# A new order for the set-up and the projection groups of an adaptive-layernorm transformer block, with every FFN weight split read from PSUM

**Profiler page.** One profiled execution on the slowest core, in us unless ns is written; L12 is line 12 of the kernel. 1 busy time (PEld: TensorE's weight loads), 2 busy tenths in 40 slices (PEclk: granted clock), 3 DMA queues, 4 the chain that ended last, 5 costly groups with the idle time before them and its releaser, 6 DMA issues. The chain is left out here.

```text
span 900.2 us, 13984 instructions
## 1 busy us (share of the span) xinstructions
PE 874.9 (97%) x4138; PEld 720.9 (80%) x4138; DVE 766.4 (85%) x1025; ACT 689.8 (77%) x1661; POOL 540.8 (60%) x460
## 2 busy tenths in 40 slices
PE   5999999999999999999999999999999999998998
PEld 5778888888888878788888888888888777778887
DVE  5899898888888988988898889888888998986755
ACT  3788888888888888888888887888888888733432
POOL 2566765765585657565747565755666584952222
PEclk9999999999999999999999999999999999999999
DMA  9010001000100001000100010001000000000001
GB/s 285 13 49 11 1 1 36 13 1 1 35 12 0 0 5 42 0 0 1 47 0 0 1 47 0 0 1 35 12 0 0 1 1 0 1 1 7 24 19 47
DMA packets 18568, 16.99 MB, mean 19 GB/s; under 512 B 3536, under 2 KB 17744, under 8 KB 18512
## 3 DMA queue, kind: packets, MB, share of 16 engines
q1 hardware_dynamic: 18512, 16.40, 6.0%
HBM read 14.30 MB, written 2.10 MB: 18 GB/s over the span
## 5 line engine op out<-in xcount | busy, mean ns | idle before, releaser
L778 PE MATMUL score<-qk 128*128 128x512 f32 x1536 | 402.4, 397 | 5.1 <-POOL qk L403 2.8
L1099 DVE TENSOR_REDUCE nmax<-score 128x1 f32<-128x1024 f32 x256 | 311.8, 1218 | 81.4 <-PE score L778 78.6
L778 PEld LDWEIGHTS score<-qk 128*128 128x128 f32 x1536 | 280.0, 188 | 68.7 <-ACT prob L636 7.8
L636 ACT ACTIVATE prob<-score,nmax 128x1024 f32<-128x1024 f32 x256 | 283.6, 1108 | 44.7 <-DVE nmax L1099 44.1
L1110 DVE SCALAR_TENSOR_TENSOR psumw<-prob,rz,psumw 128x1024 f32<-128x1024 f32 x224 | 314.6, 1405 | 0.2
L403 POOL TENSOR_TENSOR qk<-praw,qk 128x512 fp32r<-128x512 f32 x124 | 195.2, 1575 | 190.9 <-ACT qk L537 190.9
L415 POOL TENSOR_TENSOR attn<-attn,ysc 128x256 f32<-128x256 f32 x248 | 241.9, 978 | 63.2 <-ACT ysc L564 53.5
L534 ACT ACTIVATE praw<-proj 128x512 f32<-128x512 f32 x126 | 75.6, 600 | 63.9 <-PE proj L747 62.3
L564 ACT ACTIVATE ysc<-ybank,colsum 128x256 f32<-128x256 f32 x242 | 100.3, 468 | 14.1 <-POOL attn L415 7.9
L747 PE MATMUL proj<-hTh,wqkh 128*128 128x512 f32 x252 | 99.4, 394 | 0.2 <-ACT praw L534 0.2
L747 PE MATMUL proj<-hTh,wqkl 128*128 128x512 f32 x252 | 98.8, 392 | 0.0
(11 more groups left out here) (167 smaller groups left out, 1059.3 us busy)
## 6 DMA issues: line engine op xcount, KB each, us to landing
wraw<-in_L_attn_w_qkv SPq DMA_DIRECT2D x24, 256.0 KB, 3.0
x<-in_L_attn_x SPq DMA_DIRECT2D x4, 512.0 KB, 7.4
woraw<-in_L_attn_w_o SPq DMA_DIRECT2D x8, 256.0 KB, 2.7
out<-attn SPq DMA_DIRECT2D x16, 128.0 KB, 1.7
prob<-in_L_wmod SPq DMA_DIRECT2D x2, 512.0 KB, 6.4
wdraw<-in_L_ffn_wq_down SPq DMA_DIRECT2D x1, 704.0 KB, 4.6
attn<-in_L_ffn_wq_gate SPq DMA_DIRECT2D x1, 640.0 KB, 8.7
attn<-in_L_ffn_wq_up SPq DMA_DIRECT2D x1, 640.0 KB, 5.9
```

Of the source, the lines that this page charges most:

```text
L636: nc.scalar.activation(prob[:, t % 4, :], score[t % 2][:, :, :], ACT.Exp, bias=nmax[:, t % 4:t % 4 + 1], scale=1.0, accum_out=zsum[:, t % ...
L778: last = nc.tensor.matmul(score[buf][:, h, :], st[:, tile], mov[:, h * BANK:(h + 1) * BANK], start=n == 0, stop=n == 2)
L1099: nc.vector.tensor_reduce(nmax[:, t % 4:t % 4 + 1], score[t % 2][:, :, :], AX.XY, ALU.max, negate=True).then_inc(max_done, 1)
```

**Starting point.**

| | before |
|---|---|
| median of 3 runs | 901.4 us (900.98 to 903.65) |
| profiled execution | 902.04 us, span 900.2 us |
| granted TensorE clock | 0.998 of full speed |
| TensorE (PE) busy | 874.9 us, 97% |
| VectorE (DVE) busy | 766.4 us, 85% |
| ScalarE (ACT) busy | 689.8 us, 77% |
| GpSimd (POOL) busy | 540.8 us, 60% |

**Reference program.**

```
mod = (silu(c) @ wmod)  ->  sa, ca, ga, sb, cb, gb      # one row per batch
ga = (2*(ga >= 0) - 1) * max(|ga|, 0.25);  gb likewise
h  = layernorm(x) * (1 + ca) + sa                       # x: (2, 1024, 256) f32
q, k, v = split(h @ w_qkv)                              # 16 heads x 128
x  = x + ga * (softmax(q k^T / sqrt(128)) v @ w_o)
h  = layernorm(x) * (1 + cb) + sb
W  = (wq - 128) * scale[:, None]                        # gate, up, down
x  = x + gb * ((silu(h Wgate^T) * (h Wup^T)) Wdown^T)
```

**Patch.**

- The set-up is put in order of need. The loads go c, modulation matrix for attention, x block 0 in two halves, query and key weights, the other x blocks, value weights, modulation matrix for the FFN. Block 0 is normalised right after its statistics, and the first query group is projected before block 1 is transposed.
- GpSimd normalises blocks 2 and 3 and makes their high and low parts, which VectorE and ScalarE did; for blocks 0 and 1 VectorE makes the high part as a copy, where ScalarE computed it a second time. The transposes of block 2 move into step 0 and the FFN modulation (TensorE and VectorE) into step 9. An activation in the set-up asks for the exponential's table.
- A unit's groups are projected in the order queries 0, keys 0, keys 1, queries 1, and the scores begin after three low parts; the fourth is waited for at the unit's fifth tile. This holds for every unit of every pair.
- The conversion of the FFN weights is spread over the steps 0 to 9, and the six gate and up banks are split like the others, by ScalarE and VectorE from PSUM.
- In step 20 of all pairs but the last ScalarE's scaling of output tiles goes behind the exponential.

```diff
+        ORDER = (0, 2, 3, 1)
...
-        FFN_AT = dict(enumerate((4, 6, 7, 9, 11, 12, 14, 16, 22, 24)))
+        FFN_AT = dict(enumerate((6, 7, 8, 10, 11, 12, 14, 16, 22, 24)))
...
-        HT_AT = {2: 0, 3: 1}
+        XNT_AT = {0: (2, (0, 1)), 1: (3, (0,)), 2: (3, (1,))}
+        HT_AT = {1: (2, 0), 2: (2, 1), 3: (3, 0), 4: (3, 1)}
+
+        MOD_AT = 9
+        T_FIRST = 7
+        CONV_AT = {0: (0, 1), 1: (2, 3), 4: (4,), 5: (5, 6, 7), 6: (8, 9), 7: (10,), 8: (11,), 9: (12,)}
+
+        BEHIND = YSUM[1] + 1
...
+        def ffn_psum(k):
+
+            return ybank[k % 2] if k < FFN_Y else misc
...
-            load_x(0)
             with nc.allow_non_contiguous_dma(reason="a few hundred words, once"):
                 for c in range(DC):
                     sp.dma_start(cT[:, c, :], c_d[:, c * P:(c + 1) * P].rearrange("b p -> p b"))\
                       .then_inc(c_in, 16)
-            load_wmod(0, 2, wmod_in[0])
+            load_wmod(0)
+            load_x(0, 2)
+            load_x(0, 2, 2, x_in0b)
+            for w in range(2):
+                load_first(w, wqkv_in)
             load_x(1)
-            load_qkv(0)
-            load_wmod(3, 2, wmod_in[1])
             load_x(2)
             load_x(3)
+            load_first(2, wv_in)
+            load_wmod(1)
...
+            def normalise(n):
+
+                pool.wait_ge(rstd_done, n + 1)
+                if n == 2:
+
+                    pool.wait_ge(xnT_mm, n * DC)
+                for t in range(TB):
+                    tt = n * TB + t
+                    nc.gpsimd.tensor_scalar(xn_of(0, n)[:, t, :], x[:, tt, :], mv[:, tt, 0:1],
+                                            rstd[:, tt:tt + 1], ALU.add, ALU.mult).then_inc(xn_done, 1)
+
             rstd_block(0, 0)
+
+            pool.wait_ge(xn_done, TB)
+            split_wqk(0, 0)
             rstd_block(0, 1)
-            for a in range(2):
-                split_wqk(0, a)
-            rstd_block(0, 2)
-            rstd_block(0, 3)
+            pool.wait_ge(xn_done, 2 * TB)
+            split_wqk(0, 1)
+            for n in (2, 3):
+                rstd_block(0, n)
...
+            def split_hT(n, c):
+
+                cols = slice(n * BANK, (n + 1) * BANK)
+                i = n * DC + c
+                pool.wait_ge(hT_raw, i + 1)
+                nc.gpsimd.tensor_copy(hTh[:, c, cols], htmp[0][:, i % 2, :]).then_inc(hT_hi, 1)
+                pool.wait_ge(hT_hi, i + 1)
+                nc.gpsimd.tensor_tensor(hTl[:, c, cols], htmp[0][:, i % 2, :], f32(hTh[:, c, cols]),
+                                        ALU.subtract).then_inc(hT_lo, 1)
...
+                    if first and t in HT_AT:
+                        split_hT(*HT_AT[t])
...
+                    if first and t in CONV_AT:
+                        for s in CONV_AT[t]:
+                            convert(s)
...
 
...
-                                                bias=modc[:, 2 * m, c, b:b + 1],
-                                                scale=modc[:, 2 * m + 1, c, b:b + 1])
-                last.then_inc(hT_hi, 1)
-
-            def proj_out(n, par, g, bank=proj):
-
-                w, blk = g // 2, g % 2
+                last = nc.scalar.activation(htmp[m][:, i % 2, :], xnT_bank(m, n, c), ACT.Identity,
+                                            bias=modc[:, 2 * m, c, b:b + 1],
+                                            scale=modc[:, 2 * m + 1, c, b:b + 1])
+                last.then_inc(hT_raw, 1)
+                if m == 0:
+                    return
+                nc.scalar.activation(hTh[:, c, cols], xnT_bank(m, n, c), ACT.Identity,
+                                     bias=modc[:, 2 * m, c, b:b + 1],
...
-                hT_blocks(0, n)
-            for g in range(4):
-                proj_out(g, 0, g, (proj, misc)[g % 2])
-            hT_blocks(0, 2)
+            split_wqk(0, 0)
+            hT_blocks(0, 0)
+            split_wqk(0, 1)
+            for n in range(4):
+                if n == 1:
+                    hT_blocks(0, 1)
+                proj_out(n, 0, n, (proj, misc)[n % 2])
...
+                        hT_block(0, *HT_AT[t])
...
-                        nc.scalar.activation(hi, misc[0:rows, 0:cols], ACT.Copy).then_inc(ffnw_hi, 1)
-                    elif first and t - 1 in FFN_OF:
-                        k = FFN_OF[t - 1]
-                        rows, cols, hi, _ = ffn_views(ffn_banks[k])
-                        raw = ffnraw[0:rows, k % 2, 0:cols]
-                        act.wait_ge(ffnw_mm, k + 1)
-
-                        if k >= 2:
-                            act.wait_ge(ffnw_lo, k - 1)
-                        nc.scalar.activation(raw, ybank[k % 2][0:rows, 0:cols], ACT.Copy)\
-                          .then_inc(ffnw_read, 1)
-                        act.wait_ge(ffnw_read, k + 1)
-                        nc.scalar.activation(hi, raw, ACT.Copy).then_inc(ffnw_hi, 1)
...
+                    if last or t != BEHIND:
+                        scale_tiles(p, t, first, last)
...
+                    if not last and t == BEHIND:
+                        scale_tiles(p, t, first, last)
...
 
                 pe.wait_ge(wmod_in[m], 16)
                 if m:
-                    pe.wait_ge(mod_done, 1)
-                for n, kind in enumerate((3 * m, 3 * m + 1)):
...
             modulation(0)
             pe.wait_ge(const_done, 1)
             transpose_xn(0, 0)
-            transpose_xn(0, 1)
-            modulation(1)
-
+
+            pe.wait_ge(wqk_lo, 1)
+            for n, g in enumerate(ORDER):
+                if n == 1:
+                    transpose_xn(0, 1)
+                    pe.wait_ge(mod_done, 1)
+                for half in range(2):
+                    if n in (0, 2):
+
+                        pe.wait_ge(hT_lo, n + half + 1)
+                    run_proj(n, 0, g, half, (proj, misc)[n % 2], max(n - 1, 0))
             pe.wait_ge(wqk_lo, 2)
-            for g in range(4):
-                if g < 2:
-
-                    pe.wait_ge(hT_lo, (g + 1) * DC)
-                if g == 1:
-                    pe.wait_ge(mod_done, 2)
-                for half in range(2):
-                    run_proj(g, 0, g, half, (proj, misc)[g % 2], max(g - 1, 0))
-            run_proj(4, 1, 0, 0, read=3)
-            pe.wait_ge(proj_read, 4)
-            transpose_xn(0, 2)
+            for half in range(2):
+                run_proj(4, 1, 0, half, read=3)
...
                 if first:
-                    pe.wait_ge(ffnw_read, FFN_Y - 1 + c)
+                    pe.wait_ge(ffnw_split, FFN_Y - 1 + c)
...
                     if qt == 0:
+
+                        if first and j == 0:
+                            pe.wait_ge(first_lo, 3)
+                        else:
+                            pe.wait_ge(proj_lo, p * (4 * UNITS) + 4 * j - 1)
+                    if qt == TB:
 
                         if first and j == 0:
                             pe.wait_ge(first_lo, 4)
...
-                    if first and t == 1:
-                        transpose_xn(0, 3, (0,))
-                    if first and t == 2:
-                        pe.wait_ge(hT_hi, 2 * DC + 1)
-                        transpose_xn(0, 3, (1,))
+                    if first and t in XNT_AT:
+                        n, chunks = XNT_AT[t]
+                        if n == 2:
+                            pe.wait_ge(proj_read, 4)
+                        elif 1 in chunks:
+                            pe.wait_ge(hT_raw, 2 * DC + 1)
+                        transpose_xn(0, n, chunks)
...
-                    if t == T_AT:
+                    if first and t == MOD_AT:
+                        modulation(1)
+                    if t == (T_FIRST if first else T_AT):
...
                 at = slice(tiles[0], tiles[-1] + 1)
+                if negate:
+                    nc.vector.tensor_scalar_mul(mv[:, at, 0], mv[:, at, 0], -1.0)
...
-            for n in range(2):
-                dve.wait_ge(x_in[n], 16)
-                statistics(n)
+            dve.wait_ge(siluc_done, 1)
+            nc.vector.tensor_copy(scbc, siluc[:, :, :].unsqueeze(3).broadcast_to([P, DC, B, P]))\
+              .then_inc(scbc_done, 1)
+            dve.wait_ge(x_in[0], 16)
+            statistics(0)
             normalise(0, 0)
             mod_out(0)
+            dve.wait_ge(x_in[1], 16)
+            statistics(1)
+            first_hT(0, 0, 0)
+            first_hT(0, 0, 1)
             normalise(0, 1)
-            split_hTs(0, 0)
-            mod_out(1)
-            split_hTs(0, 1)
             dve.wait_ge(x_in[2], 16)
-            statistics(2)
+            statistics(2, True)
             first_split(0)
-            first_split(1)
-            normalise(0, 2)
-            first_split(2)
-            first_split(3)
+            first_hT(0, 1, 0)
+            first_hT(0, 1, 1)
             dve.wait_ge(x_in[3], 16)
-            statistics(3)
+            statistics(3, True)
+            for n in range(1, 4):
+                first_split(n)
...
```

(120 more changed lines are left out.)

86 lines of the change are left out of this document (42 added, 44 removed).

**Predicted.** The prediction took TensorE to bound the kernel, busy 97% of the span, except in the set-up and the first pair, where VectorE is as full. Its terms, -4 + 2 - 2 = -4 us, gave 897.4 us, range 892.5 to 902.0.

**Effect.** Change in run time: -0.86%.

The changed kernel takes 893.71 us (median of 4 runs, 893.49 to 894.75) against 901.83 us of the kernel before on the same chip: a ratio of 0.9914 with a 95% interval of 0.9898 to 0.9929, 8.1 us faster. The profiled execution took 893.93 us, with a span of 892.1 us (900.2 us before).

What follows compares the result with a forecast made beforehand.

Steps and rivals of the forecast that it cites:

- +2 in the first pair: First pair of heads: moved modulation and FFN banks against work taken off VectorE and ScalarE, put at 2 us longer.
- about 4 us earlier: Set-up: the first scores, which started at 30.73 us, were estimated to start about 4 us earlier, new gaps included.
- an earlier load of the modulation matrix: Set-up: the first wait, 7.6 us for the modulation matrix, was to fall by perhaps 2 us.
- the second modulation leaving the path: Set-up: 3.41 us of TensorE just before the first projection was to leave the path to the first scores.
- one group less to split: Set-up: one of four groups need not be split before the first scores; no separate size given.
- new gaps: Set-up: first projection waits for each half of hT, keys 0 for block 1, taking back part; no size.
- the modulation costs 3.41 us where TensorE has little slack: First pair, step 9: the modulation comes back with its 3.41 us, where TensorE has little slack.
- six banks cost VectorE 4.0 us where it is full: First pair: six more FFN banks cost VectorE 6 x 0.67 = 4.0 us where it is already full.
- about 2 of the 4.4 us of waits: Later pairs: group order and moved scaling take about 2 us off score waits, 2.8 for low parts, 1.6 for exponentials.
- the prediction's own slower case: First ten steps: GpSimd falls behind and holds projections, VectorE and TensorE pay 4.0 and 3.41 us; about 904 us; slower 0.15.

**Why the prediction was right about the direction and short on the size.**

The prediction was 897.4 us in a range of 892.5 to 902.0, as the sum of -4 us in the set-up, +2 in the first pair and -2 in the later pairs. The kernel took 893.7 us, 8.1 us less than before. The main cause is that the first scores start earlier: VectorE's first maximum over them comes at 27.72 us instead of 32.52. With the old order of the set-up put back (loads, blocks 0 and 1 together, second modulation ahead of the first projection) it comes at 33.83 us, about 1.6 us of which is a fall of the clock in that trace, and the kernel takes 898.1 us, 4.3 us more than a kernel timed beside it that has only the loads put back. One of its five executions, at 893.2 us, is an exception without an explanation. The second cause is that the scores of the later units start after three groups: with that wait alone put back to four the kernel takes 897.2 us, 3.5 us more than the changed one.

- **Set-up, "about 4 us earlier": the first scores start 4.6 us earlier and their first maximum 4.8, but of the three reasons one was wrong and one was not tested.** The prediction named an earlier load of the modulation matrix (2 us), the second modulation leaving the path, and one group less to split. The wait for the load got 0.9 us shorter, and it doesn't matter: with the old order of the loads it is 7.64 us again, the first maximum comes at 27.24 us, no later, and the kernel takes 893.8 us. The modulation does matter: put back in the set-up it delays the first maximum by 2.2 us, less than its 3.41 us, as TensorE waits 1.36 us there in any case. No run lets the first scores wait for four groups again; with the old order put back and three groups kept the first maximum comes at 33.83 us, or near 32.2 without the fall of the clock (an estimate), against 32.52 before the change. What the prediction saw only as a source of new gaps was the largest piece: projecting the first group from block 0 before block 1 is touched. With both blocks handled together the first projection starts at 18.24 us instead of 15.30, and the first maximum comes 4.45 us later, about 1.6 us of which is a fall of the clock in that trace. The pieces overlap and don't add up.
- **First pair, "the modulation costs 3.41 us where TensorE has little slack": wrong.** In step 9 it takes 1.84 us, since TensorE is at its higher rate there and was not in the set-up. And TensorE had the slack: with the modulation out of step 9 it waits 2.25 us for VectorE in the same place. In the trace without it in which the clock did not fall there, that of the kernel with the whole order of the set-up put back, unit 1 (steps 8 to 15) is 0.26 us shorter (27.74 against 28.00 us), which is the time that VectorE's two instructions of the modulation fill; TensorE's 1.84 us cost nothing that these traces show. A TensorE that is busy 94% of a stretch, as it was before the change in the one from 57 to 79 us, need not be the bound there when VectorE is busy 97%.
- **First pair, "six banks cost VectorE 4.0 us where it is full": the cost is there, but sending them the old way would not have saved it.** Unit 1 got 4.62 us longer, with VectorE busy 27.30 of 28.00 us and TensorE's work there 4.6 us more. Unit 0 (steps 0 to 7) got 3.61 us shorter, with 3.7 us less work on VectorE, 4.7 on ScalarE and 2.3 on TensorE; part of it went to GpSimd and part to unit 1, and no run shows the shares. The net is +1.0 us where +2 was forecast. With the banks sent through SBUF and GpSimd again VectorE has 4.5 us less in unit 1, and in the trace the first pair is still 2.1 us longer, because TensorE then waits 3.3 us for weights that GpSimd converts too late. The medians differ by 0.8 us only, and the executions overlap, so a saving of 2 to 4 us is ruled out but a loss isn't shown. GpSimd is busy 22.87 of 23.20 us in unit 0: it was the engine without room, as the prediction's own slower case had it, only on the side of the old way.
- **Later pairs, "about 2 of the 4.4 us of waits": right in kind, too small.** The six middle pairs and the last pair got 1.69 + 1.19 = 2.9 us shorter, and all of that returns, to 0.1 us, when the scores wait for four low parts. So close a match is partly luck, as the middle pairs take 561.0 to 562.5 us in six traces in which their code is the same. The waits for low parts fell from 2.8 us to none. Those for exponentials went from 1.6 to 2.4 us, and lie between 0.3 and 2.4 in these six, so what the moved scaling gained can't be told.
- **Not in the sum: 1.4 us at the end.** In the profile before, TensorE's granted clock is 0.94 from 800 to 830 us, in the profile after 1.00, with the same code. Of eight traces (both kernels and six variants of the changed one), which all have the same wait of 2.4 us there, five show the fall. The Trainium skill (TensorE: Matmul & The Clock Gate, What's actually happening) says that TensorE runs at half rate by default, that activity releases it, and that the same kernel, from one execution to the next, can run a different number of matmuls slow at its start. The fall here is at the end, but it too comes and goes with the same code. Without it the two profiles differ by 6.7 us, against 8.1 us between the medians; how much of it is in the medians isn't known.

So the sum was short by 4 us: 0.8 in the set-up, 1.0 in the first pair, 0.9 in the later pairs and 1.4 in the clock. All three forecast terms erred on the cautious side, and that the fourth went the same way was luck. In the first pair the modulation was counted in full, though TensorE was waiting anyway.

**What to carry to other kernels.**

Order a set-up by the first product that the long loop needs, and let that product start on the first block alone; here this was worth more than the order of the loads, which changed nothing. Before charging moved work to an engine, ask which engine bounds that very stretch: in a step where TensorE waited for VectorE, 1.84 us of matmuls cost nothing that could be seen, and 0.26 us of VectorE's time cost 0.26. Where a unit waits for several evicted parts, order them so that the last is needed late; a single count in one wait was worth about 3.5 of 900 us.

**What the runs showed of the hardware.**

TensorE's clock fell behind waits in busy stretches, but not behind each. It fell behind, or near the end of, waits of 2.05, 2.25 and 2.69 us, and once behind two of 1.23 and 0.26 us. A wait of 2.27 us, in the place of the 2.25, was not followed by a fall, and the wait of 2.4 us near the end was in five of eight traces. While the clock was down matmuls of 512 columns started 0.43 us apart instead of 0.23, the lower of the two levels (1.2 against 2.4 GHz), and the granted clock of the stretches reads 0.50 to 0.58. In the set-up two such falls cost about 1.6 us each (eight matmuls, 0.20 us each); the one behind 2.25 us left its unit 0.47 us longer than the same unit without a fall (28.21 against 27.74 us). At the start of the kernel the column reads 1.00 although the first projection's matmuls are as slow: the durations (0.63 us, then 0.39) show the rate there, and the column doesn't. In the kernel before twelve projection matmuls ran at the lower rate, up to 25.4 us; in the changed one six, up to 18 us.

VectorE's accumulation of the probabilities, which takes 1.27 us when undisturbed, takes up to 2.42 us beside GpSimd; the median of the 224 is 1.28. The timeline of the changed kernel, steps 6 to 9:

```profile
45.79 1.28 DVE L1193 SCALAR_TENSOR_TENSOR psumw<-prob,rz,psumw 128x1024 f32<-128x1024 f32 x1
...
53.24 2.06 DVE L1193 SCALAR_TENSOR_TENSOR psumw<-prob,rz,psumw 128x1024 f32<-128x1024 f32 x1
...
54.20 2.76 POOL L485 TENSOR_SCALAR wdraw<-wdraw,sdn 128x768 f32<-128x768 int32 x2
...
56.88 2.42 DVE L1193 SCALAR_TENSOR_TENSOR psumw<-prob,rz,psumw 128x1024 f32<-128x1024 f32 x1
56.93 1.29 POOL L414 TENSOR_TENSOR wol<-woraw,woh 128x512 fp32r<-128x512 f32 x1
```

The Trainium skill (SBUF — State Buffer, Who interferes with whom) says that a VectorE instruction with two SBUF inputs contends with a GpSimd instruction that reads SBUF. The last two rows agree: they start together, and the accumulation takes 1.15 us more than alone, close to the 1.29 us of GpSimd's instruction. In the first row the accumulation takes no longer than alone, but GpSimd's conversion beside it does:

```profile
45.92 1.49 POOL L481 TENSOR_SCALAR attn<-attn,sgu 128x256 f32<-128x256 int32 x1
```

The median of the eleven such conversions is 0.48 us. So there the overlap cost GpSimd about 1.0 us, and a look at VectorE's rows alone would miss it.
